# Attention rows: deeper lead of the all-edges matmuls, early mixes, and a later copy of the edge sums

### What does this kernel compute?

```python
node_feats = (x @ W.T + b).reshape(num_nodes, num_heads, half)
logit_parent = (node_feats * a[None, :, :half]).sum(axis=-1)
logit_child = (node_feats * a[None, :, half:]).sum(axis=-1)
attn_logits = logit_parent[:, None, :] + logit_child[None, :, :]
attn_logits = jax.nn.leaky_relu(attn_logits, 0.2)
attn_logits = jnp.where(jnp.abs(adj_matrix)[..., None] != 0.0, attn_logits, 0.0)
attn_probs = jax.nn.softmax(attn_logits, axis=1)
out = jnp.einsum('ijh,jhc->ihc', attn_probs, node_feats)
```

### Which lines change?

The all-edges matmuls run four tiles ahead rather than two. Where a chunk's half is complete, the mixes of the earlier of its two head pairs (0, 1 and 4) for the first half of the columns are issued at the opening of the next group, ahead of TensorE's wait for the edge sums; the other three follow at steps 5 to 7 in place of six at steps 5 to 10. ScalarE copies the edge sums after its masks of the second step of the next group, no longer at the end of the group that made them.

```diff
-        LEAD = 2
+        LEAD = 4
...
-        GATHER = {**{5 + k: (0, k) for k in range(6)}, **{13 + k: (1, k) for k in range(6)}}
+        EARLY, LATE = (0, 1, 4), (2, 3, 5)
+        GATHER = {**{5 + i: (0, k) for i, k in enumerate(LATE)}, **{13 + i: (1, k) for i, k in enumerate(EARLY + LATE)}}
...
-                        if k == 0:
+                        if k == LATE[0]:
                             pe.wait_ge(sums_ready, n * 4 + 4)
                             pe.wait_ge(zsums_ready, n + 1)
+                        if k == EARLY[0]:
+                            pe.wait_ge(sums_ready, n * 4)
+                            pe.wait_ge(zsums_ready, n)
                             pe.wait_ge(num_taken, mixed(c, side, half) + 1)
                             pe.wait_ge(den_taken, mixed(c, side, half) + 1)
...
                                 if first:
+                                    if g == 2 or g == 0 and tail:
+                                        for k in EARLY:
+                                            gather(c, n, 0 if g == 2 else 1, 0, k)
                                     pe.wait_ge(zsums_ready, n + 1)
...
-                            for k in range(6):
+                            for k in EARLY + LATE:
                                 gather(c, c * PAIRS, 1, half, k)
...
                                 if j == 1 and (g > 0 or tail):
+                                    take_pairs(c - (g == 0), n - 1, (g - 1) % 4, tail)
                                     for i in (2, 3):
                                         make_rho(n - 1, g + 1, i)
...
-                            take_pairs(c, n, g, tail)
 
                     def after(c):
+                        take_pairs(c - 1, c * PAIRS - 1, 3, True)
                         for i in (2, 3):
```

### Where does the old version spend its time?

How to read it: one execution, slowest core, us unless ns; L and a number is a source line. 1 busy time by engine, 2 the same in 40 slices (tenths; PEclk the granted TensorE clock), 3 DMA queues, 4 the chain that set the end, 5 groups by cost and what they waited for, 6 DMA issues and landing times. The chain is left out here.

```text
span 2263.1 us, 22136 instructions
## 1 busy us (share of the span) xinstructions
PE 1803.7 (80%) x7213; PEld 1010.0 (45%) x7213; DVE 1413.7 (62%) x2061; ACT 1268.8 (56%) x1527; POOL 360.7 (16%) x340
## 2 busy tenths in 40 slices
PE   7899995566994643999999999999999955407993
PEld 2433331555773221555555555555555521305772
DVE  2788883444663266776778677867696752305774
ACT  2344441455671167887878687878787822204451
POOL 0000000573562000000000000000000000572553
PEclk7999996588996666999999999999999986558997
DMA  5699972614664215200310031002201003514665
GB/s 213 222 319 314 315 250 89 261 52 140 212 223 134 78 77 175 78 19 28 103 43 24 1 104 46 29 19 75 70 33 38 1 23 125 230 53 131 215 212 163
DMA packets 136449, 279.26 MB, mean 123 GB/s; under 512 B 17114, under 2 KB 95578, under 8 KB 116762
## 3 DMA queue, kind: packets, MB, share of 16 engines
q1 hardware_dynamic: 126362, 257.36, 34.0%
q0 software_dynamic: 9984, 20.60, 2.7%
HBM read 209.66 MB, written 80.50 MB: 128 GB/s over the span
## 5 line engine op out<-in xcount | busy, mean ns | idle before, releaser
L1541 ACT ACTIVATE rows_picked<-rows_u,rows_big_gap 128x1024 fp8e4<-128x1024 f32 x640 | 691.2, 1139 | 121.5 <-PE rows_sel_ps L1487 103.1
L1487 PE MATMUL rows_sel_ps<-rows_picked,attn_vz 128*102 128x512 fp8e4 x2048 | 530.1, 380 | 28.0 <-DVE rows_sums L1594 22.4
L1650 DVE TENSOR_TENSOR rows_picked<-rows_picked,rows_edges 128x512 int32<-128x512 int32 x512 | 346.0, 685 | 110.3 <-ACT rows_picked L1541 99.2
L1582 DVE TENSOR_SCALAR rows_picked<-rows_u,attn_gap 128x1024 fp8e4<-128x1024 f32 x384 | 286.0, 745 | 130.6 <-PE rows_sel_ps L1487 128.4
L1487 PEld LDWEIGHTS rows_sel_ps<-rows_picked,attn_vz 128*102 128x102 bf16 x2048 | 256.4, 126 | 236.7 <-DVE rows_picked L1650 30.1
L1463 PE MATMUL rows_pair_ps<-rows_edges,attn_vz 128*102 128x512 fp8e4 x1024 | 300.7, 380 | 54.2 <-DMA rows_edges<-edge_bytes 54.2
L302 PE MATMUL graph_feat_ps<-graph_sim,graph_g 128*128 128x512 f32 x512 | 237.0, 606 | 11.1 <-ACT graph_sim L334 11.1
L616 POOL IOTA route_rank_i<- 128x256 int32 x2 | 0.9, 444 | 1512.4 <-issue 1120.0
L954 POOL DMA_INDIRECT sums<-ffn_y_rows,ffn_taken x184 | 193.4, 1051 | 187.4 <-DVE ffn_y_rows L993 144.1
L1463 PEld LDWEIGHTS rows_pair_ps<-rows_edges,attn_vz 128*102 128x102 bf16 x1024 | 130.2, 127 | 176.2 <-issue 101.6
L334 ACT ACTIVATE graph_sim<-graph_sim 128x2048 f32<-128x2048 f32 x64 | 122.3, 1911 | 150.1 <-DVE graph_sim L376 150.1
(11 more groups left out here) (201 smaller groups left out, 2068.8 us busy)
## 6 DMA issues: line engine op xcount, KB each, us to landing
graph_adj<-adj SPq DMA_DIRECT2D x64, 1024.0 KB, 8.0
ffn_wts<-ffn_pack SPq DMA_DIRECT2D x23, 1066.0 KB, 5.5
ffn_wts<-ffn_pack SPq DMA_DIRECT2D x23, 1024.0 KB, 5.0
edge_bytes<-graph_edges SPq DMA_DIRECT2D x64, 256.0 KB, 8.2
rows_edges<-edge_bytes SPq DMA_DIRECT2D x64, 256.0 KB, 3.3
rows_u<-u_rows SPq DMA_DIRECT2D x16, 1024.0 KB, 4.5
ffn_slots<-spare_rows SPq DMA_DIRECT2D x2, 5980.0 KB, 23.2
ffn_taken<-ffn_slots SPq DMA_DIRECT2D x46, 260.0 KB, 5.5
```

Source lines behind the costliest of these rows:

```text
L1487: last = nc.tensor.matmul(sel_ps[0:2 * PART, i, hf, :], vz[:, j, g, i * 2 * PART:(i + 1) * 2 * PART], mask(picked[:, (n * TILES + j) % RIN ...
L1541: last = nc.scalar.activation(mask(picked[:, (n * TILES + j) % RING, i, :]), u[:, g % 2, i, :], ACT.Relu, bias=big_gap[:, j, h:h + 1], sca ...
L1582: nc.vector.tensor_scalar(mask(picked[:, (n * TILES + j) % RING, i, :]), u[:, g % 2, i, :], gap[:, j, h:h + 1], 2.0, ALU.is_lt, ALU.mult, ...
L1650: nc.vector.tensor_tensor(picked[:, (n * TILES + j) % RING, :, :], picked[:, (n * TILES + j) % RING, :, :], edges[:, j:j + 1, :].broadcast ...
```

### How fast was the old version?

| | |
|---|---|
| median of 3 runs | 2265.66 us (2262.84 to 2266.37) |
| the profiled execution's own time | 2264.86 us |
| its span in the profile | 2263.1 us |
| TensorE (PE) busy | 1803.7 us, 80% |
| VectorE (DVE) busy | 1413.7 us, 62% |
| ScalarE (ACT) busy | 1268.8 us, 56% |
| ScalarE masks (L1541), busy | 691.2 us |
| masked matmuls (L1487), busy | 530.1 us |
| all-edges matmuls (L1463), busy | 300.7 us |

### What was expected?

The prediction took TensorE to set the pace in the attention rows, standing still mainly between head pairs. Openings 26 us plus end about 4, less about 1 at the start, gave 29 us: 2236 us, range 2228 to 2250.

### Did it help?

Run time went down by 1.7%.

The kernel after the change took 2227.09 us (median of 6 runs, 2225.21 to 2232.09) against 2265.70 us before (6 runs): a ratio of 0.9832, 95% interval 0.9816 to 0.9848, so 38.6 us or 1.7% less.

A forecast was written before the change was run, and what follows sets the result against it.

The forecast's parts named there:

- 26 us for the openings: Where one head pair gives way to the next in the attention rows: 15 openings gain 1.5 to 2.5 us each, 26 taken.
- The start: First group of the attention rows: five tiles ahead need the second block of edges, costing about 1 us.
- The end: Last mixes: three go into the 2.9 us wait for the last sums, eight slow ones run faster; gain about 4 us.
- ScalarE's part: At openings, ScalarE no longer waits for the last all-edges tile, so masks and VectorE's sums start sooner; no separate size.
- The late copy at the other seven openings: Where holes are copied before an opening, the edge-sum copy lands about 2 us after TensorE's last masked matmul; early mixes cover that.
- the slower outcome of 2290 us: Later copy holds TensorE at every opening, masked matmuls wait; 2 us more per opening gives 2290 us; chance of slower 0.04.

### Why was the prediction right in its mechanism and wrong in its size?

**The main cause.** At each of the 15 openings TensorE had lost 2.2 to 2.5 us, and after the change it loses nothing. Before, sixteen matmuls from the first all-edges matmul of an opening to the next step's took 5.7 to 6.0 us, against 3.46 at the spacing of 0.216 us that a stream of them keeps; over the 15 openings that is 35.8 us lost. After, twenty take 4.32 us, and twenty with six mix instructions 6.89 us, which is the bare stream. (Seven openings, those where a chunk's half is complete, carry the early mixes; eight don't.) From the first to the last masked matmul the stage went from 939.1 to 902.3 us: 36.8 us, the 35.8 and about 0.9 of two tiles' all-edges matmuls that are now done ahead of the first masked matmul, of the 38.6 us by which the kernel is faster.

The holes closed in two ways. At the seven openings with mixes, these six instructions fill 2.57 us, while the last sums are done 5.1 us after the opening's first matmul, little sooner than before (5.6 to 5.7). At the other eight the last sums are done after 3.0 to 3.9 us instead of 5.4 to 5.5, because ScalarE, which had waited 28.9 us in all at the copies of the edge sums of these eight, comes to the next pair's masks sooner; no added work is needed there, for with the lead put back to two, and so with the sixteen matmuls of before, these openings lose nothing either.

**The failed step: 26 us for the openings.** The prediction put their gain between 1.5 us each, from the list of waits, and 2.5 us each, from the one opening that it measured, and took 26 us, 1.73 each, "as a little waiting should stay". It was 35.8 in place of 26, and this term put the time, 2227.1 us, below the range of 2228 to 2250. Two smaller amounts go with it. The start was mis-sized the other way, which hid part of the miss. And the medians differ by 2.0 us more than the stage does, in code that the change leaves alone, from a cause that no run shows; the stage's 36.6 us by themselves would have given 2229.1, just inside the range. Both grounds for going under 2.5 were wrong.
- The list of waits is too low for TensorE. In the opening that it measured, the list names three waits of 0.97, 0.46 and 0.19 us, 1.62 in all, for 2.5 lost (lines below). A matmul that nothing follows is shown for some 0.38 us, and in a stream the next starts 0.216 us after it, so each restart costs some 0.16 us more than the idle time shown; and the wait of the second of the four masked matmuls is listed only at its weight load (0.41 us). The Trainium skill, page "TensorE: Matmul & The Clock Gate", section "Step-by-step: what each phase is for", says that a stream hides the drain of one matmul behind the next and that a single one cannot hide it; this trace agrees, as far as the ends that the profile models go (0.379 us median of one, 0.216 us from one start to the next).
- No waiting stayed, because the sums end sooner than TensorE comes for them. In the same opening after the change the last sums are done 0.9 us before the next masked matmul starts (1339.65 and 1340.56 us).

The masked matmuls of that opening in the kernel before:

```profile
1353.86 0.93 PE L1487 MATMUL rows_sel_ps<-rows_picked,attn_vz 128*102 128x512 fp8e4 x2 [0.97 <-DVE rows_sums L1594]
1354.37 0.12 PEld L1487 LDWEIGHTS rows_sel_ps<-rows_picked,attn_vz 128*102 128x102 bf16 x1 [0.41 <-DVE rows_sums L1594]
...
1355.25 0.42 PE L1487 MATMUL rows_sel_ps<-rows_picked,attn_vz 128*102 128x512 fp8e4 x1 [0.46 <-DVE rows_sums L1594]
...
1355.86 0.42 PE L1487 MATMUL rows_sel_ps<-rows_picked,attn_vz 128*102 128x512 fp8e4 x1 [0.19 <-DVE rows_sums L1594]
```

**The start: a loss of about 1 us said, 4.7 measured.** With five tiles of all-edges matmuls ahead, the first masked matmul came 10.3 us after the first matmul of the stage, not 5.6. The fifth tile lies in the second block of edges, whose load is issued behind two loads of 1 MB (rows_u, for the first two head pairs); TensorE waited 3.54 us for it, with six hole matmuls standing behind the wait, which before had run while the masks were made. Right behind the wait the granted clock was 0.50, and the eight matmuls up to the first masked one took 3.24 us, against 1.73 at the full spacing. With the lead put back to two the first masked matmul came after 5.5 us, and the stage 944.0 us, not 948.1; the kernel took 2222.4 us, though its interval overlaps that of the whole change.

**The end: 4 us said, 4.5 measured.** Three of the six last mixes went into the wait for the last sums, and they stayed at the full clock: 1.00 granted, where the mixes after the wait of 2.88 us had had 0.61 in the stretch right behind that wait.

**ScalarE's part: right, but not by the later copy alone.** The prediction had the sums come sooner because ScalarE no longer waits for the last all-edges tile, and that is what closed the eight openings without mixes. But either of two parts of the change brings it about. With the copy put back to the end of its group the kernel took 2227.9 us, no different from 2227.1. The longer lead completes the edge sums two steps sooner and cuts ScalarE's wait at eight copies from 28.9 to 3.0 us, wherever the copy stands. In the same way the longer lead is not needed beside the later copy: 2222.4 us with a lead of two. Each does the other's work at those eight openings. The early mixes have no such substitute as far as the runs go: without them at the openings the kernel took 2249.9 us, and alone they brought 2243.8. The longer lead with neither other part was not run. With the copy put back, the last sums at the seven openings with mixes are done 6.0 us after the opening's first matmul, and twenty matmuls without mixes take 4.3; so it is an estimate that TensorE would still wait there.

**The late copy at the other seven openings: right.** The prediction said that the copied edge sums land about 2 us after TensorE's last masked matmul there, and that the early mixes cover it. Without the mixes TensorE waited 2.2 us for them at each of those seven openings. That wait is the germ of the slower outcome of 2290 us that the prediction named; that fell because all seven are covered by mixes of 2.57 us, and at the eight others the copy runs while TensorE is still in the old group.

### What carries over to other kernels?

Price a hole on TensorE by the time between two matmuls that are in both traces, less the stream's spacing for the matmuls between; the list of waits leaves part of it out, here 13.4 of 35.8 us. When several parts of a change aim at one wait, ask of each which occurrences it alone can close: here two parts stood in for each other, and one of them (the longer lead) cost some 4 us of the stage, at its start, for nothing beside the other. A prefetch distance that is raised inside a loop also raises what the first pass needs, so look at the order of the loads that feed it.

### What did the runs show of the hardware that was not expected?

Waits of the same length left TensorE's clock at its full level or not, and short ones could bring it down. In the kernel without early mixes seven openings each had a wait of 2.2 us after a dense group at a granted clock of 1.00. After five of them the next matmuls were slowed, as in the opening with 0.70 and then 0.64 granted, the mean of a stretch at the lower level of 1.2 GHz and one at 2.4 GHz; those openings took 5.9 to 6.04 us for twenty matmuls. After the other two the twenty took 4.36 us. With the early mixes alone, eight openings each had waits of 0.7 to 0.8, 0.46 and 0.2 us, again after a dense group at 1.00. Behind three of them the granted clock fell to 0.50, and the groups that followed took 1.6 to 1.7 us longer. The kernel before had the same waits at these eight openings and up to 0.97 us at the seven others, and stayed at 1.00 at all of them. What decides is not shown. The Trainium skill, page "TensorE: Matmul & The Clock Gate", section "HAM oscillation — how this bites in real kernels", warns that waits between bursts of matmuls bring the lower clock back. Here it came back behind shorter waits than those of its example: five times in seven behind one of 2.2 us, and three times in eight behind waits of at most 0.81 us, for up to 1.7 us each.
